# Routing two streams' mixtures of experts in one chain, and rearranging constants, idle products, normalisations and MLP gates around it

**Trace summary.** The page is one execution under the profiler, slowest core; times in us unless marked ns, Lnnn a source line. Parts: engine busy times, 40 slices in busy tenths (PEclk is TensorE's granted clock), DMA queues, the critical chain, the costliest instruction groups (busy, mean ns, idle before and its releaser), DMA issues.

```text
span 515.2 us, 11367 instructions; the slowest of 8 cores (505.5 to 515.2 us)
## 1 busy us (share of the span) xinstructions
PE 450.6 (87%) x4661; PEld 279.8 (54%) x4661; DVE 331.2 (64%) x854; ACT 224.8 (44%) x394; POOL 167.0 (32%) x222
## 2 busy tenths in 40 slices
PE   8789988799898998999987997889987988999777
PEld 3266665266654665467553664346664454667535
DVE  6677365578566447576464785788847349885552
ACT  4565131266353220554423652546652335565331
POOL 5840030390100001000112001599841118997231
PEclk9899577999979999999898999999999999999999
DMA  5857010000100000000010000000000000000001
GB/s 126 183 142 211 1 26 17 1 1 13 25 7 0 1 0 2 1 2 3 17 25 2 1 1 1 1 1 1 4 3 0 1 0 1 2 3 3 1 2 41
DMA packets 12056, 11.29 MB, mean 22 GB/s; under 512 B 6066, under 2 KB 9060, under 8 KB 12004
## 3 DMA queue, kind: packets, MB, share of 16 engines
q1 hardware_dynamic: 12004, 10.56, 8.2%
HBM read 8.45 MB, written 0.52 MB: 17 GB/s over the span
## 4 chain that ended last, share of the span: by engine, by line
PE 61%; DVE 23%; ACT 10%; issue 3%; POOL 1%; DMA 1%; DVEq 0%; POOLq 0%
PE bank_o L733 5%; PE bank_s L720 5%; PE bank_s L705 4%; PE bank_j L1477 3%; DVE row_max L811 3%; PE bank_s L301 3%; PE bank_s L1401 3%; PE bank_o L1095 3%; DVE probs L813 3%; ACT probs L790 2%; PE bank_s L309 2%; ACT probs_t L1507 2%; PE bank_s L1076 2%; PE bank_s L1082 2%; PE bank_j L749 2%
## 5 line engine op out<-in xcount | busy, mean ns | idle before, releaser
L397 POOL TENSOR_TENSOR root<-var,minus_half 128x4 f32<-128x4 f32 x16 | 16.4, 1031 | 212.0 <-DVE var L373 212.0
L811 DVE TENSOR_REDUCE row_max<-bank_s 128x16 f32<-128x1024 f32 x32 | 39.2, 1224 | 33.7 <-PE bank_s L705 33.6
L781 ACT ACTIVATE probs_t<-bank_s 128x512 f32<-128x512 f32 x64 | 34.8, 594 | 32.3 <-PE bank_s L720 32.3
L720 PEld LDWEIGHTS bank_s<-ident,probs 128*128 128x128 f32 x256 | 28.3, 143 | 32.3 <-ACT probs L790 31.8
L1548 POOL TENSOR_TENSOR keys<-keys 128x1024 f32<-128x1024 f32 x16 | 37.8, 2364 | 24.5 <-DVE keys L1590 24.5
L720 PE MATMUL bank_s<-ident,probs 128*128 128x128 f32 x256 | 35.8, 284 | 9.7 <-ACT probs L790 9.7
L790 ACT ACTIVATE probs<-probs 128x1024 f32<-128x1024 f32 x32 | 33.8, 1057 | 22.4 <-DVE probs L813 22.2
L813 DVE TENSOR_TENSOR probs<-bank_s,row_max 128x1024 f32<-128x1024 f32 x32 | 39.2, 1224 | 1.1
L733 PE MATMUL bank_o<-values,probs_t 128*64 128x18 f32 x1024 | 37.2, 216 | 0.0
L705 PE MATMUL bank_s<-keys,q_t 64*64 64x512 f32 x256 | 34.8, 601 | 2.7 <-DVE keys L516 1.9
L733 PEld LDWEIGHTS bank_o<-values,probs_t 128*64 128x64 f32 x1024 | 34.0, 143 | 5.6 <-issue 5.2
(11 more groups left out here) (320 smaller groups left out, 1035.2 us busy)
## 6 DMA issues: line engine op xcount, KB each, us to landing
w<-in_moe SPq DMA_DIRECT2D x3, 512.0 KB, 7.1
w_qkv<-in_wqkv SPq DMA_DIRECT2D x2, 768.0 KB, 6.9
keys<-k_t SPq DMA_DIRECT2D x64, 16.0 KB
w_up<-in_up SPq DMA_DIRECT2D x2, 341.0 KB, 7.1
x<-in_x_in SPq DMA_DIRECT2D x2, 256.0 KB, 4.1
ctx<-in_ctx_t SPq DMA_DIRECT2D x2, 256.0 KB, 4.3
mask<-in_mask_l SPq DMA_DIRECT2D x8, 64.0 KB, 6.3
w_lo<-in_lo SPq DMA_DIRECT2D x2, 256.0 KB, 7.4
```

The lines of the kernel that those rows point to most:

```text
L720: last = pe.transpose(turned_4[:, c, r, :], probs_flat[:, at:at + P], ident[:, :])
L781: act.activation(st.probs_t[:, c * PAIRS // 2:(c + 1) * PAIRS // 2, :], turned_4[:, c, :, :], ACT.Copy).then_inc(pt_ready.sem, 1)
L811: dve.tensor_reduce(st.row_max[:, :], scores_3, AX, ALU.max).then_inc(max_ready.sem, 1)
```

**Starting point.**

- median time: 514.17 us (513.85 to 527.82, three runs)
- profiled execution, its own time: 516.9 us
- profiled span, slowest core (core 1): 515.2 us (cores: 505.5 to 515.2)
- TensorE busy: 450.6 us, 87%
- VectorE busy: 331.2 us, 64%
- ScalarE busy: 224.8 us, 44%
- GpSimd busy: 167.0 us, 32%
- chain that ended last: TensorE 61%, VectorE 23%, ScalarE 10%, issue 3%
- idle products, bank_o and bank_s, line 309: 102 of 421 ns and 75 of 455 ns on average

**Reference program.**

```python
x = x + L0_xattn(layernorm(x), ctx)        # plain
x = x + L0_ffn(layernorm(x))               # low-rank experts, one chosen of 4
x = x + L1_xattn(layernorm(x), ctx)        # masked
x = x + L1_ffn(layernorm(x))               # mixture below
x = x + L2_xattn(layernorm(x), ctx, mask)  # mask per sequence, relu
x = x + L2_ffn(layernorm(x))               # channel mix
x = x + L3_xattn(layernorm(x), ctx, mask)
x = x + L3_ffn(layernorm(x))               # two layers: local attention, gated MLP

def L1_ffn(x):                             # 16 experts, 64 wide, 4 chosen
    probs = softmax(x @ gate_w.T)
    topk_w, topk_idx = top_k(probs, 4)
    topk_w = topk_w / sum(topk_w)
    scores = scatter(topk_w, topk_idx)     # ties: the lower index first
    act = silu(x @ w1) * (x @ w3)          # for every expert
    return sum_e(act @ w2 * scores)

def L3_layer(x):
    h = shift_token(x)
    q, k, v = split(h @ wqkv)              # 8 heads of 64
    q, k = rotary(l2norm(q) * qs, l2norm(k) * ks)
    x = x + local_attention(q, k, v) @ wo
    h = layernorm(shift_token(x)) * lg + lb
    a, g = split(h @ w1 + b1)              # 341 each
    return x + (a * gelu(g)) @ w2 + b2
```

**Change tried.** The routing of both streams becomes one chain on tiles that hold both streams, executed in stream 1's turn; stream 0 only copies its router output. A running sum (`tensor_tensor_scan`) over all entries, with a factor of 0 at the head of each token's row, takes the place of four rounds of copy and add. Gate and up products of a mixture's first two chunks stand ahead of the transposed gates, and `hidden` has three buffers. Copies of constants, the weights of the channel mix and the mask of L3 go from VectorE to GpSimd, and 52 idle steps ahead of them are dropped. Idle products are put at other waits or in other numbers. The normalisations ahead of L1 and L3 run in one piece (`joined`) and those attentions have no lead. In local attention the rotary products come before the squares, and the turned queries and keys are copied in two halves. The MLP's gate product of a chunk is issued one chunk ahead, and two table loads of ScalarE are moved ahead of a wait.

```diff
-            on_dve, on_act, on_pool = ... if first else (range(0, 3), range(3, 5), range(5, KH))
+            on_dve, on_act, on_pool = ... if first else (range(0, 4), range(4, KH - 1), range(KH - 1, KH))
...
 def layer_norm(..., joined=False):
                     if query:
+                    keep_clock(pe, st.bank_o[:, :], 2)
                     wait_loaded(pe, query)
...
-                yield
+                if not joined:
+                    yield
                 dve.wait_ge(root_ready.sem, root_ready.at(1))
...
             def scalar(act):
                 yield
+                if layer is not None:
+                    use_table(act, TABLE_GELU)
                 act.wait_ge(xt_in_psum.sem, xt_in_psum.at(1))
...
 def cross_attention(...):  turn_probs(u)
-                    if u == 0 and name == "L0" and st.i == 0:
-                        pe.wait_ge(v_even.sem, v_even.at(0))
-                        pe.wait_ge(v_odd.sem, v_odd.at(0))
-                    if u == 0 and st.i == 0:
-                        keep_clock(pe, st.bank_o[:, :], 6)
+                    if u == 0 and name == "L2" and st.i == 0:
+                        keep_clock(pe, st.bank_o[:, :], 8)
+                    if u == GT - 1 and st.i == 1:
+                        pe.wait_ge(added.sem, added.at(u - 1))
+                        keep_clock(pe, st.bank_j[:, :], 4)
...
+        def mixture_routing():
+            return {n: counting(streams[1], n, count) for n, count in (
+                ("chain", 13), ("norm_ready", STREAMS), ("top_ready", STREAMS * GT), ("picked", 1),
+                ("logit_ready", 1), ("expo_ready", 1), ("gates_ready", 3))}
-        def mixture(st):
+        def mixture(st, routing):
...
+            routes = st.i == STREAMS - 1
+            if routes:
+                routing.update(mixture_routing())
...
-            hidden = st.wide[0:2]
+            hidden = st.wide[0:3]
...
 (tensor)
                 last.then_inc(router_in_psum.sem, 1)
-                gate(0)
+                if not routes:
+                    gate(0)
+                yield
+                if not routes:
+                    yield
+                if routes:
+                    gate(0)
                 up(0)
                 yield
-                keep_clock(pe, st.bank_o[:, :], 5)
+                gate(1)
+                yield
+                keep_clock(pe, st.bank_o[:, :], MIX_IDLE[st.i])     # (0, 0)
                 pe.wait_ge(gates_ready.sem, gates_ready.at(3))
...
                 last.then_inc(gates_in_psum.sem, 1)
+                up(1)
                 yield
...
-                    if c + 1 < EC:
-                        gate(c + 1)
-                        up(c + 1)
+                    if c + 2 < EC:
+                        gate(c + 2)
+                        up(c + 2)
...
 (scalar)
-                use_table(act, TABLE_EXP)
-                silu(0)
-                act.wait_ge(logit_ready.sem, logit_ready.at(1))
-                act.activation(st.small["b"][:, :, :], st.small["a"][:, :, :], ACT.Exp).then_inc(expo_ready.sem, 1)
+                if routes:
+                    use_table(act, TABLE_EXP)
+                    act.wait_ge(logit_ready.sem, logit_ready.at(1))
+                    act.activation(rows_of(both["b"][:, :, :, :]), rows_of(both["a"][:, :, :, :]), ACT.Exp)\
+                       .then_inc(expo_ready.sem, 1)
+                yield
+                if not routes:
+                    yield
+                silu(0)
+                yield
+                silu(1)
...
 (vector: choose)
-                    src, at = "e", 1
-                    for dst in ("f", "g", "f", "g"):
-                        step(dve.tensor_copy(small[dst][:, :, 0:at], small[src][:, :, 0:at]))
-                        step(dve.tensor_tensor(small[dst][:, :, at:], small[src][:, :, at:],
-                                               small[src][:, :, 0:EXPERTS - at], ALU.add))
-                        src, at = dst, 2 * at
+                    step(dve.tensor_tensor_scan(
+                        both["g"][:, :, :, :].rearrange("p s u c -> p (s u c)"), goes_on[:, :],
+                        both["e"][:, :, :, :].rearrange("p s u c -> p (s u c)"), 0.0, ALU.mult, ALU.add))
...
-                compare()
-                choose()
-                weigh()
-                yield
+                copy_router()
+                if routes:
+                    compare()
+                    choose()
+                    weigh()
+                yield
+                if not routes:
+                    yield
                 times(0)
                 yield
+                times(1)
+                yield
...
 local_attention
-                        pe.wait_ge(products.sem, products.at(3 * t))
+                        pe.wait_ge(squared.sem, squared.at(t))
...
-                if st.i == 0:
-                    keep_clock(pe, bank_ts[:, 0, :], 9)
+                keep_clock(pe, bank_ts[:, 0, :], 13 if l == 0 and st.i == 0 else 0)
...
+                keep_clock(pe, bank_v[:, :], 4 if l == 0 or st.i == 1 else 0)
                 pe.wait_ge(xt_ready.sem, xt_ready.at(2))
...
                 def square_qk(t):
-                    act.wait_ge(qk_in_psum.sem, qk_in_psum.at(t + 1))
+                    act.wait_ge(products.sem, products.at(3 * (t + 1)))
...
                 def copy_turned_qk(t):
-                    act.wait_ge(qk_turned.sem, qk_turned.at(t + 1))
-                    act.activation(qk_t, bank_ts[:, :, :], ACT.Copy).then_inc(qk_copied.sem, 1)
+                    for c in range(2):
+                        act.wait_ge(qk_turned.sem, qk_turned.at(2 * t + c + 1))
+                        act.activation(qk_t[:, :, c * 2 * P:(c + 1) * 2 * P],
+                                       bank_ts[:, c, :].rearrange("p (i t) -> p i t", i=2), ACT.Copy)\
+                           .then_inc(qk_copied.sem, 1)
...
                 def rotate(t):
-                    dve.wait_ge(squared.sem, squared.at(t + 1))
+                    dve.wait_ge(qk_in_psum.sem, qk_in_psum.at(t + 1))
...
 gated_mlp (tensor)
+                gate(0)
+                for c in range(NC):
+                    up(c)
+                    if c + 1 < NC:
+                        gate(c + 1)
                     yield
...
-        shared_stages = [load_weights(), idle(2), low_rank, draw_masks(), idle(52),
+        shared_stages = [load_weights(), idle(2), low_rank, draw_masks(),
                          copy_constants(streams[0]), mix, rotary]
...
-            todo.append(layer_norm(st, st.x, st.x_t[:, :], stride=ROUND // 2, idle=(4, 0)))
+            todo.append(layer_norm(st, st.x, st.x_t[:, :], stride=ROUND // 2, idle=(5, 2)))
             todo.append(low_rank_experts(st, low_rank.made))
-            todo.append(layer_norm(st, st.x, st.x_t[:, :], query="L1", idle=(9, 3)))
-            todo.append(cross_attention(st, "L1", scale, mask=masks["L1"], bias_made=low_rank.made))
+            todo.append(layer_norm(st, st.x, st.x_t[:, :], query="L1", stride=ROUND // 4, idle=(1, 1), joined=True))
+            todo.append(cross_attention(st, "L1", scale, mask=masks["L1"], lead=0, bias_made=low_rank.made))
             todo.append(prepare_keys(st, "L2", project=False))
-            todo.append(layer_norm(st, st.x, st.x_t[:, :], idle=(4, 0)))
-            todo.append(mixture(st))
-            todo.append(layer_norm(st, st.x, st.q_t[:, :], idle=(9, 3)))
+            todo.append(layer_norm(st, st.x, st.x_t[:, :], idle=(7, 2)))
+            todo.append(mixture(st, mix_routing))
+            todo.append(layer_norm(st, st.x, st.q_t[:, :], idle=(12, 3)))
```

More of the change, by code:

```diff
@@ L53 @@
 MASK_BOUND = 3e38
+MIX_IDLE = (0, 0)
 ATTENTIONS = ("L0", "L1", "L2", "L3")
@@ L183, in build_program @@
         ln_gb = [sb(f"ln_gb{l}", [P, 2]) for l in range(DEPTH)]
+        both = {n: sb("small_" + n, [P, STREAMS, GT, 16]) for n in "abcdefgh"}
+        both_tiny = {n: sb("tiny_" + n, [P, STREAMS, GT]) for n in "abcdef"}
+        both_top8 = sb("top8", [P, STREAMS, GT, 8])
+        both_gates = sb("gates", [P, STREAMS, GT, P])
+        both_high, both_mid = (sb("gate_" + n, [P, STREAMS, GT, EXPERTS], BF16) for n in ("high", "mid"))
+        goes_on = sb("goes_on", [P, STREAMS * GT * EXPERTS])
         class Stream:
@@ L214, in __init__ @@
                 self.route = own("route", [P, GT, ROUTE])
[L215 to L218, removed]
+                self.small = {n: both[n][:, i, :, :] for n in "abcdefgh"}
+                self.tiny = {n: both_tiny[n][:, i, :] for n in "abcdef"}
+                self.gates = both_gates[:, i, :, :]
                 self.gates_t16 = own("gates_t16", [P, GTOK], BF16)
-                self.gate_high, self.gate_mid = (own("gate_" + n, [P, GT, EXPERTS], BF16) for n in ("high", "mid"))
                 self.padded = own("padded", [P, GSEQ, S + 1])
@@ L242, in build_program, with rows_of @@
         shared = Shared()
+        def rows_of(t):
+            return t.rearrange("p s u c -> p (s u) c")
```

(92 more changed lines are left out.)

82 lines of the change are left out of this document (46 added, 36 removed).

**Outcome.** The edit saved 4.0% of the run time.

The changed kernel takes 493.12 us (492.58 to 493.84, six runs); its ratio to the kernel before is 0.9599, with a 95% interval of 0.9583 to 0.9615. That is about 20.6 us, and the time is inside the range of the prediction.

What follows compares the result with a forecast made beforehand. The prediction took chains of small operations that TensorE waits for to set the end where the change acts. Mixture 8.5 us, table loads 2.6, idle products 1.9, copies 3 and the rest 4 made 20 us: 494 us, range 485 to 504.

Steps and rivals of the forecast that it cites:

- One routing for both streams instead of two: Mixture: one joint routing chain of about 7 us replaces two of 12.7 us together, so 6 us go.
- Gate products moved into the wait: Mixture: three gate products of 0.86 us each move into the routing's wait; with the joint routing, the mixture gives 8.5 us.
- Two GELU table loads of 1.28 us and nine idle products of 1.94 us off the chain: Loads move ahead of a wait, 2.6 us; idle products on the chain are dropped in the second layer, 1.9 us.
- Copies in halves: Local attention: ScalarE begins copying during the second half of the transposes; about 0.4 us a tile, perhaps 3 us over both layers.
- Normalisations in one piece, no leads, constants off VectorE: Shorter normalisations, missing leads and VectorE's relief of constants were put at 4 us together.
- The way to a slower kernel, half speed for want of idle products in the joint routing: Four further half-speed stretches of some 12 us cost 6 us each; with GpSimd held up, about 522 us; slower by over 2%: 0.04.

**Why the prediction was right, and which of its steps were not.**

**Main cause.** The change shortens the path and keeps TensorE's clock. The second is about as large as the first, and in these runs it came only with both halves of the change together. With the new order but the idle products of before, the kernel took 510.2 us; with the old order but the new idle products 512.8; with both 493.1, against 514 to 516 before. Two single gains of some 6 and 3 us would add up to 9; the change gives 21. The mean granted clock of the slowest core, on average over the executions, was 0.944 with the new order alone, 0.956 with the new products alone and 0.982 with both, against 0.952 to 0.954 before. In the new order with old products the granted clock of the slowest core was 0.59 to 0.68 in four stretches of 8 to 14 us where the changed kernel has 1.00. By a fit over the spans and mean clocks of the cores of all eight kernels (3.3 us for each 0.01 of clock), the path at clock 1.0 went from 497 to 485 us, 12 us, and the loss to the clock on the slowest core from about 16 to 6 us. This division is worked out from the fit, not measured in one run; the four times are.

**The total, forecast at 494 us, was right by luck; the way to it was only partly so.** The sum of 20 us held no term for the clock. Of the 20 us that it counted as path, some 12 came; the clock gave about 10. The two misses cancelled.

- *One routing for both streams instead of two, 6 of the 8.5 us forecast for the mixture: right for the routing, too large for the kernel.* VectorE's two chains of 6.3 us each became one of 6.2 (about 7 was forecast). But with the mixture alone changed the stage became only 4 to 5 us shorter on each core, of which the kernel's time showed 1 to 2 (512.9 us), since the clock of its slowest core was down to 0.94.
- *Gate products moved into the wait, the other 2.5 us: wrong.* Six gate and up products were done by the end of the last routing before, and six after. In the whole change the stage became 5.5 us shorter on the slowest core, which now has full clock in it; before, its clock was 0.57 around the first routing. So the clock has a share in these 5.5 us too.
- *Two GELU table loads of 1.28 us and nine idle products of 1.94 us off the chain: they went.* In the trace after, the chain passes from the copy of the normalised tokens straight to the first product of the MLP, and between the down products there is no idle product. The two layers took 196.4 us on the slowest core before, at a mean clock of 0.99, and 190.8 us after on a core at 1.00, 5.6 us less; on the slowest core after they took 195.5, because its clock fell again in the MLPs, at the end to 0.81 (from 482 to 492 us), where 24 down products took 3.21 us in place of 2.68. What each piece is worth there was not parted by a run. The Trainium skill, "ScalarE: Activation LUTs", section "What ACT_TABLE_LOAD costs", gives 1283 ns for a load; the 1.28 us of this trace agrees.
- *Copies in halves, 3 us: wrong.* With the local attention in its old order the kernel took 493.59 us, 0.5 us more. The forecast took the time of two rows on the chain for time of the kernel, but another path through the local attention is as long: with the new order the last chain runs through VectorE there, with the old one through the copies, and the two layers take 190.8 us either way at full clock.
- *Normalisations in one piece, no leads, constants off VectorE, 4 us together: too small.* Between cores that kept their clock, the start became 2 to 3 us shorter (61.5 and 62.1 to 59.4 us) and the low-rank experts with the L1 attention 2.2 (65.8 to 63.6); the channel mix with the L3 attention became 2.4 shorter (65.9 to 63.5), with some 3 us at half speed in it before. That is 6 to 7 us, a little of it clock. The L1 and L3 attentions alone gained more, but the stages ahead of them grew by 1.2 to 1.5 us. No run parts these pieces.
- *The way to a slower kernel, half speed for want of idle products in the joint routing: did not come in the changed kernel.* TensorE was busy 2.45 of 4 us there, at a clock of 1.00. The danger was real: with the mixture alone changed, and none of the new products ahead of it, the clock was 0.57 around the joint routing even on the core that lost least, and with the new order and the old products it was 0.62 there on the slowest core. Its price, 6 us for a stretch of some 12 us at half speed, is near what was measured: without the products at the last tile some 10 us at half speed lengthened the second attention by 4.4 us. The forecast thought of the clock as a risk alone. The trace of before already had the gain in it: four of eight cores fell to half speed between 48 and 64 us and ended the first attention at 66.4 to 69.7 us, while cores 2 and 6, at full speed, ended it at 62.1 and 61.5. The clock of all cores by stretch, priced, would have given a term of its own.

The Trainium skill, "TensorE: Matmul & The Clock Gate", section "What's actually happening", has the two levels of 1.2 GHz when idle and 2.4 GHz when busy. The trace agrees on the levels: before, one core executed 47 products at a granted clock of 0.51 and another 95 at 1.00 in the same 6 us at the end of the first attention. But the first of them was at the lower level while it was busy for all of the 6 us.

**What stays open.** Which of the changed idle products are needed with which of the shortened waits was tried only for those at the last tile (4.1 us without them). Whether the old order would keep its clock with the old and the new products at once, or with more of them, was not run; with the four at the last tile added to it the kernel took 513.4 us. Why one core falls and another does not, on the same instructions, and why the clock goes to 0.81 in the last MLP, no run here shows.

**What to carry to other kernels.**

Read the granted clock of every core by stretch before costing a change, and give it a term of its own: here each 0.01 of the mean clock went with 3.3 us of a core's span, and the slowest core sets the time. Idle products and the length of the waits they fill belong together; test them together too, as either alone gave 3 to 6 us of 21. Before crediting work moved into a wait, count what TensorE already did in the old waits.

**What the runs showed of the hardware that was not expected.**

A wait of 1.10 us at the same instruction, for the exponential of a stream's last tile, stood on all eight cores of one execution of the kernel before; beside it four cores went to half speed and four did not. Once lost, the clock stayed at 0.50 to 0.51 for the next 12 us on the slowest core, although TensorE was busy all of 50 to 62 us. A third level showed beside 0.50 and 1.00: on the slowest core after, the granted clock was 0.81 from 482 to 492 us. Without the four products at the last tile one core kept a mean clock of 0.998 over its 483.3 us while another of the same execution had 0.966 and took 497.0. Changed alone, a mixture that was 4 to 5 us shorter on each core moved the time of the kernel by only 1 to 2 us.
